# Linear attention and a routed feed-forward on one core: the state product and the normaliser product joined into 1152 columns, with the division moved to GpSimd

## The edit

The running sums of k move beside those of k x v, so that one VectorE product of 1152 columns and one reduction to 144 columns (`sums`, four buffers) replace the wide and the narrow pair. The multiplication by the inverse denominator moves from VectorE to GpSimd, with heads innermost, and the weights of v and of the output are permuted to match. TensorE's q, k and v matmul shares a bank with the sums of k, and its wait names the joined product of tile t in place of `zq`. The diff also shortens the inverse square root from 17 to 13 VectorE operations, and writes out the loops of all stages.

```diff
 def run_steps(eng, body, first, lo, hi, last, unroll, ring):
-    for s in range(first, lo):
+    for s in range(first, last):
         body(s, s % ring)
-    with eng.Fori(0, (hi - lo) // unroll) as i:
-        for s in range(lo, lo + unroll):
-            body(i * unroll + s, s % ring)
-    for s in range(hi, last):
-        body(s, s % ring)
...
-RSTD_STEPS = 17
+RSTD_STEPS = 13
...
+        trio = [ctx.enter_context(nc.psum_tensor(f"banks{3 * i}", [P, 1536], F32)) for i in range(2)]
-        ps_qkv = [bank[0], bank[1]]
-        ps_s = [pair[1], pair[2]]
+        ps_s = [trio[0][:, 0:KVW + D], trio[1][:, 0:KVW + D]]
+        ps_qkv = [trio[0][:, KVW + D:KVW + 4 * D], trio[1][:, KVW + D:KVW + 4 * D]]
...
# GpSimd, for tile t - 2, behind the outer products of tile t
+            def normalized(t, u):
+                pool.wait_ge(s_recip, t + 1)
+                at_least(pool, s_att_t, t - 1)
+                nc.gpsimd.tensor_tensor(att[:, u % 2, :]..., sums[:, u, 0:D]..., rden[:, u, :]..., ALU.mult)
...
# VectorE
-                    dve.wait_ge(s_z, t + 1)
-                    nc.vector.tensor_tensor(zq[:], ps_qkv[u % 2][:, 3 * D:4 * D], qk[:, u, 0:D],
-                                            ALU.mult).then_inc(s_chain, 1)
...
                     dve.wait_ge(s_s, t + 1)
                     nc.vector.tensor_tensor(
-                        prod[:].rearrange("p (h m d) -> p h m d", h=NH, m=HD),
+                        prod[:].rearrange("p (m c) -> p m c", c=D),
...
+                        ALU.mult).then_inc(s_prod, 1)
-                    nc.vector.tensor_tensor(att[:, 1 - u % 2, :]..., num[:]..., rden[:]..., ALU.mult)
-                    nc.vector.tensor_reduce(den[:], zq[:].rearrange("p (h d) -> p h d", h=NH), AX,
-                    nc.vector.tensor_reduce(num[:], prod[:].rearrange("p (n d) -> p n d", d=HD), AX,
+                    nc.vector.tensor_reduce(sums[:, u, :], prod[:].rearrange("p (n d) -> p n d", d=HD), AX,
...
# TensorE
-                    ins = nc.tensor.matmul(ps_qkv[u % 2][:, 3 * D:4 * D], upto[:], qk[:, u, D:2 * D],
-                                           start=True, stop=True)
+                    nc.tensor.matmul(ps_s[u % 2][:, Z0:Z0 + D], upto[:], kvq[:, u, K0:K0 + D], start=True, stop=True)
...
                 if live(t + 2, NT):
                     pe.wait_ge(s_xnT, t + 3)
-                    at_least(pe, s_chain, CH * t + Z_READ[odd])
+                    at_least(pe, s_prod, t + 1)
                     nc.tensor.matmul(ps_qkv[u % 2][:, 0:3 * D], ones_bf[:], bias_rows[:, 0:3 * D],
```

More of the change, by code:

```diff
@@ L61, in run_quads @@
     assert (hi - lo) % 2 == 0
[L62 to L69, removed]
+    for q in range(first, last):
         for k in range(4):
@@ L105, in rstd_steps @@
     yield series.done(tensor(t, mean_even, mean_odd, ALU.subtract))
-    yield series.done(tensor(ve, sq_even, sq_odd, ALU.add))
+    yield series.done(fused(out=ve, in0=sq_even, scalar=width * EPS, in1=sq_odd, op0=ALU.add, op1=ALU.add))
+    series.wait()
+    yield series.done(fused(out=t, in0=t, scalar=0.25, in1=t, op0=ALU.mult, op1=ALU.mult))
     yield series.done(tensor(mean2, mean_even, mean_odd, ALU.add))
     series.wait()
-    yield series.done(scalar(ve, ve, 1.0 / width, EPS, ALU.mult, ALU.add))
-    yield series.done(fused(out=t, in0=t, scalar=0.25, in1=t, op0=ALU.mult, op1=ALU.mult))
+    yield series.done(fused(out=ve, in0=ve, scalar=1.0 / width, in1=t, op0=ALU.mult, op1=ALU.add))
     series.wait()
-    yield series.done(tensor(ve, ve, t, ALU.add))
+    yield series.done(scalar(y.bitcast(I32), ve.bitcast(I32), -0.5, RSQRT_MAGIC, ALU.mult, ALU.add))
     series.wait()
-    yield series.done(scalar(t.bitcast(I32), ve.bitcast(I32), 1, None, ALU.logical_shift_right))
+    yield series.done(tensor(t, y, y, ALU.mult))
     series.wait()
[L117 to L124, removed]
+    yield series.done(tensor(t, t, ve, ALU.mult))
+    series.wait()
+    yield series.done(fused(out=t, in0=t, scalar=-10.0 / 3.0, in1=t, op0=ALU.add, op1=ALU.mult))
+    series.wait()
+    yield series.done(fused(out=y, in0=t, scalar=5.0, in1=y, op0=ALU.add, op1=ALU.mult))
+    series.wait()
+    yield series.done(tensor(t, y, y, ALU.mult))
+    series.wait()
+    yield series.done(fused(out=t, in0=t, scalar=-27.0 / 1024.0, in1=ve, op0=ALU.mult, op1=ALU.mult))
+    series.wait()
+    yield series.done(fused(out=rs, in0=t, scalar=0.5625, in1=y, op0=ALU.add, op1=ALU.mult))
     series.wait()
     yield fused(out=nm, in0=mean2, scalar=-0.5, in1=rs, op0=ALU.mult, op1=ALU.mult)
-RSTD_STEPS = 17
-BIAS_AT = 14
-NORMS_IN_STEP = (6, 6, 6)
+RSTD_STEPS = 13
+BIAS_AT = 10
+NORMS_IN_STEP = (5, 5, 4)
 ALLOC_STEPS = 17
@@ L219, in build @@
         rl = sb("rl", [P, 2, 2 * D])
-        qk = sb("qk", [P, 4, 2 * D])
         vv = sb("vv", [P, 2, CW])
@@ L223, in build @@
         carry = sb("carry", [P, CW])
-        kv = sb("kv", [P, 4, KVW])
-        zq = sb("zq", [P, D])
+        kvq = sb("kvq", [P, 4, KVW + 2 * D])
         den = sb("den", [P, NH])
-        rden = sb("rden", [P, NH])
-        prod = sb("prod", [P, KVW])
-        num = sb("num", [P, D])
+        rden = sb("rden", [P, 4, NH])
+        prod = sb("prod", [P, KVW + D])
+        sums = sb("sums", [P, 4, CW])
         att = sb("att", [P, 2, D])
@@ L279, in build @@
         token_i = sb("token_i", [P, ST], I32)
-        pair = [ctx.enter_context(nc.psum_tensor(f"banks{2 * i}", [P, 1024], F32)) for i in range(4)]
-        bank = [pair[i // 2][:, 512 * (i % 2):512 * (i % 2 + 1)] for i in range(8)]
+        trio = [ctx.enter_context(nc.psum_tensor(f"banks{3 * i}", [P, 1536], F32)) for i in range(2)]
+        last_two = ctx.enter_context(nc.psum_tensor("banks6", [P, 1024], F32))
+        bank = [trio[i // 3][:, 512 * (i % 3):512 * (i % 3 + 1)] for i in range(6)]
+        bank += [last_two[:, 0:512], last_two[:, 512:1024]]
         CHUNKS = [(0, 4), (4, 12), (12, NT)]
@@ L314, in build @@
         s_s = sem("state_summed")
-        s_chain = sem("attention_steps")
+        s_carry = sem("state_masked")
+        s_prod = sem("state_times_q")
+        s_sums = sem("head_sums_ready")
+        s_added = sem("carried_added")
+        s_den = sem("denominator_ready")
         s_recip = sem("denominator_inverted")
@@ L366, in build @@
         s_out = sem("output_stored")
-        CH = 6
-        Z_READ, S_READ = [2, 1], [3, 2]
+        Z0, K0, Q0 = KVW, KVW, KVW + D
         SN = RSTD_STEPS + 1
@@ L394, in _ @@
                 if c == 0:
-                    for n, w in enumerate((wq, wk, wv)):
+                    for n, w in enumerate((wk, wq, wv)):
                         sp.dma_start(w_qkv[:, n * D:(n + 1) * D], w).then_inc(s_w, 16)
@@ L430, in _ @@
             nc.gpsimd.iota(row_index_less[:], [[0, 1]], 1 - HD, 1, **whole)
-            nc.gpsimd.iota(head_start[:, 0:D].rearrange("p (h d) -> p h d", h=NH), [[HD, NH], [0, HD]], 0, 0, **whole)
-            nc.gpsimd.iota(head_start[:, D:CW], [[HD, NH]], 0, 0, **whole).then_inc(s_iota, 1)
+            nc.gpsimd.iota(head_start[:].rearrange("p (m h) -> p m h", h=NH), [[0, HD + 1], [HD, NH]], 0, 0,
+                           **whole).then_inc(s_iota, 1)
             nc.gpsimd.iota(row_start[:], [[0, 1]], 0, P, **whole).then_inc(s_iota, 1)
@@ L442, in step1 @@
                 pool.wait_ge(s_elu, 2 * (t + 1))
-                at_least(pool, s_att, t - 3)
-                nc.gpsimd.tensor_tensor(qk[:, u, :], ex[:, u % 2, :], rl[:, u % 2, :], ALU.add).then_inc(s_qk, 1)
+                at_least(pool, s_prod, t - 3)
+                at_least(pool, s_q_t, t - 3)
+                nc.gpsimd.tensor_tensor(kvq[:, u, K0:K0 + 2 * D], ex[:, u % 2, :], rl[:, u % 2, :],
+                                        ALU.add).then_inc(s_qk, 1)
                 pool.wait_ge(s_qk, t + 1)
                 pool.wait_ge(s_v, t + 1)
[L447 to L450, removed]
+                at_least(pool, s_s, t - 3)
+                k = kvq[:, u, K0:K0 + D].rearrange("p (o h d) -> p o h d", h=NH, o=1).to_broadcast([P, HD, NH, HD])
+                v = vv[:, u % 2, 0:D].rearrange("p (m h o) -> p m h o", h=NH, o=1).to_broadcast([P, HD, NH, HD])
+                nc.gpsimd.tensor_tensor(kvq[:, u, 0:KVW].rearrange("p (m h d) -> p m h d", h=NH, m=HD),
                                         k, v, ALU.mult).then_inc(s_kv, 1)
-            run_steps(pool, step1, 0, 4, 28, NT, 8, 4)
+            def normalized(t, u):
+                pool.wait_ge(s_recip, t + 1)
+                at_least(pool, s_att_t, t - 1)
+                nc.gpsimd.tensor_tensor(att[:, u % 2, :].rearrange("p (m h) -> p m h", h=NH),
+                                        sums[:, u, 0:D].rearrange("p (m h) -> p m h", h=NH),
+                                        rden[:, u, :].rearrange("p (o h) -> p o h", o=1).to_broadcast([P, HD, NH]),
+                                        ALU.mult).then_inc(s_att, 1)
+            for t in range(NT + 2):
+                if t < NT:
+                    step1(t, t % 4)
```

(77 more changed lines are left out.)

## The program it belongs to

```python
# x: (16, 256, 128), 16 heads of 8; 4096 tokens = 32 tiles of 128
q = elu(n(x) @ Wq + bq) + 1; k = elu(n(x) @ Wk + bk) + 1; v = n(x) @ Wv + bv     # n = layernorm
# for each batch row and head, over the 256 positions:
s = s + outer(k_i, v_i)              # 8 x 8 state of a head
z = z + k_i
value_i = (q_i @ s) / (q_i . z + 1e-06)
x = x + n(values @ Wo + bo)
# then: x = x + n(shared(n(x)) + the chosen one of 16 experts(n(x)))
```

## Where the time went without the edit

| quantity | value |
|---|---|
| median time (range) | 365.23 us (363.82 to 366.6) |
| profiled execution, its span | 364.09 us, 362.3 us |
| busy over the span: TensorE, VectorE, ScalarE, GpSimd | 75%, 82%, 52%, 53% |
| 80 to 100 us (stage 1): TensorE, VectorE, GpSimd busy of 20 us | 20.00, 19.67, 14.48 us |
| 180 to 200 us (stage 2): TensorE, VectorE busy of 20 us | 15.95, 17.55 us |
| 280 to 300 us (stage 3): TensorE, VectorE busy of 20 us | 18.94, 18.45 us |
| granted TensorE clock in these three stretches | 1.00, 0.91, 1.00 of full speed |

### Profiler output for the unedited kernel

How to read it: one execution, slowest core, us unless ns; L and a number is a source line. 1 busy time by engine, 2 the same in 40 slices (tenths; PEclk the granted TensorE clock), 3 DMA queues, 4 the chain that set the end, 5 groups by cost and what they waited for, 6 DMA issues and landing times.

```text
span 362.3 us, 7540 instructions
## 1 busy us (share of the span) xinstructions
PE 271.7 (75%) x1493; PEld 191.1 (53%) x1494; DVE 295.6 (82%) x1243; ACT 190.0 (52%) x573; POOL 192.4 (53%) x221
## 2 busy tenths in 40 slices
PE   0457899999999994828798787831999989999200
PEld 0213555565656552514575555520999988888100
DVE  4599899999999999896988978650379999999950
ACT  1623456565656541447556554212798978886000
POOL 5056376767677772200055444571006788887871
PEclk9989899999999997877989899995899999999755
DMA  4999950000000000000011111226950101100000
GB/s 126 317 423 344 348 166 2 3 0 0 0 0 0 0 0 1 0 0 0 3 61 59 59 55 49 74 90 204 356 165 15 32 28 34 36 33 32 25 5 0
DMA packets 20263, 28.45 MB, mean 79 GB/s; under 512 B 2285, under 2 KB 15476, under 8 KB 19856
## 3 DMA queue, kind: packets, MB, share of 16 engines
q1 hardware_dynamic: 16624, 21.57, 17.6%
q0 software_dynamic: 3040, 6.37, 5.1%
q10 hardware_dynamic: 576, 0.26, 0.3%
HBM read 15.57 MB, written 13.60 MB: 81 GB/s over the span
## 4 chain that ended last, share of the span: by engine, by line
PE 52%; DVE 24%; issue 8%; DMA 5%; POOL 3%; ACT 2%; DVEq 1%; SPq 1%; ACTq 0%; POOLq 0%
PE banks L1147 12%; PE banks L1026 12%; PE banks L1155 5%; PE banks L1049 5%; DMA rows<-in_x 4%; PE banks L1113 3%; PE banks L1141 3%; DVE scratch L122 2%; PE banks L1055 2%; POOL sorted_rows L475 2%; PE banks L1014 2%; DVE hT L831 1%; PE banks L1047 1%; PE banks L1070 1%; DVE prod L735 1%
## 5 line engine op out<-in xcount | busy, mean ns | idle before, releaser
L1026 PE MATMUL banks<-kv,upto 128*128 128x512 f32 x128 | 63.5, 620 | 1.3 <-POOL kv L450 1.3
L450 POOL TENSOR_TENSOR kv<-qk,vv 128x1024 f32<-128x1024 f32 x32 | 62.5, 1954 | 3.2 <-POOL qk L444 1.4
L1147 PE MATMUL banks<-xsT,w_now 128*128 128x128 f32 x376 | 54.5, 290 | 0.5 <-DVE hT_e L965 0.5
L491 POOL DMA_INDIRECT out<-rows,token_i x47 | 46.8, 996 | 11.4 <-issue 10.4
L444 POOL TENSOR_TENSOR qk<-ex,rl 128x256 f32<-128x256 f32 x32 | 23.3, 727 | 54.0 <-ACT ex L549 54.0
L1147 PEld LDWEIGHTS banks<-xsT,w_now 128*128 128x128 f32 x376 | 47.3, 197 | 2.5 <-issue 0.8
L475 POOL DMA_INDIRECT sorted_rows<-rows,slot_i x32 | 31.7, 990 | 30.5 <-DVE slot_i L821 22.5
L735 DVE TENSOR_TENSOR prod<-banks,qk 128x1024 f32<-128x1024 f32 x32 | 38.8, 1212 | 3.1 <-PE banks L1026 1.7
L757 DVE TENSOR_REDUCE num<-prod 128x128 f32<-128x1024 f32 x32 | 38.7, 1208 | 0.0
L965 DVE TENSOR_TENSOR hT_e<-silu_e,banks 128x256 f32<-128x256 f32 x47 | 19.6, 416 | 20.4 <-ACT silu_e L626 17.9
L485 POOL TENSOR_TENSOR rows<-rows,yn 128x128 f32<-128x128 f32 x40 | 18.5, 462 | 31.4 <-DVE yn L957 28.7
(11 more groups left out here) (153 smaller groups left out, 679.5 us busy)
## 6 DMA issues: line engine op xcount, KB each, us to landing
sorted_rows<-rows SPq DMA_DIRECT2D x3, 1950.0 KB, 12.0
rows<-sorted_rows SPq DMA_DIRECT2D x11, 520.0 KB, 5.9
w_exp<-in_gate_up SPq DMA_DIRECT2D x4, 1024.0 KB, 9.2
w_exp_down<-in_down SPq DMA_DIRECT2D x8, 256.0 KB, 8.6
out<-rows,token_i POOLq DMA_INDIRECT x47
rows<-in_x SPq DMA_DIRECT2D x1, 512.0 KB, 9.3
sorted_rows<-rows,slot_i POOLq DMA_INDIRECT x32
rows<-sorted_rows SPq DMA_DIRECT2D x1, 390.0 KB, 5.6
```

Of the source, the lines that this page charges most:

```text
L450: nc.gpsimd.tensor_tensor(kv[:, u, :].rearrange("p (h m d) -> p h m d", h=NH, m=HD), k, v, ALU.mult).then_inc(s_kv, 1)
L491: nc.gpsimd.indirect_dma_start(out=out_rows, out_offset=bass.IndirectOffsetOnAxis(ap=token_i[:, j - 1:j], axis=0), in_=rows[:, j - 1, 0:D] ...
L1026: ins = nc.tensor.matmul(ps_s[u % 2][:, cols], upto[:], kv[:, u, cols], start=True, stop=True)
L1147: ins = nc.tensor.matmul(ps_gue[u % 2][:, c * P:(c + 1) * P], w_now[:, u % 2, c * P:(c + 1) * P], xsT[:, u % 2, :], start=True, stop=True)
```

## A guess before measuring

The prediction took TensorE to set stage 1's end before, and a serial loop through the joined product after the change. It summed 365 + 36 - 12 to about 389 us, 8 times in 10 between 373 and 405.

## Measured

The edit cost 6.9% of the run time.

The changed kernel takes 388.82 us (median of ten runs, 387.04 to 391.58); the kernel before took 364.18 us beside it (median of ten). The ratio is 1.0688, with a 95% interval from 1.0641 to 1.0735: slower by about 7%.

A forecast was written before the change was run, and what follows sets the result against it.

The forecast's parts named there:

- The main cause: Stage 1: the q, k and v matmul of tile t+2 waits for tile t's joined product, making a serial loop; +36 us.
- The size of a tile: Stage 1: 1.92 us to the product, 1.37 for it, about 1.7 to the next running sums; about 5.0 against 3.64.
- How many tiles pay: Stage 1: some 27 tiles each take 1.35 us more, +36 us.
- What stands against the loss: Shorter inverse roots in setup, stages 2 and 3 and tail: 7 us; written-out loops and lighter VectorE late in stage 1: 5.
- The case on the other side: Stage 1: product overlaps TensorE work, tile near 3.5 us, roots and loops give 12 us: 352 us; faster by over 1%: 0.08.
- The clock: TensorE's new gaps could lower its granted clock and add to the forecast time; no size given.

## Review

### Why the prediction was right

The forecast was 389 us and the kernel took 388.82. The mechanism and the main terms were right; that the two numbers lie within 0.2 us is partly luck, since the runs themselves spread from 387.04 to 391.58 us.

- **The main cause.** The forecast said that the q, k and v matmul of tile t+2, which used to wait for the small normaliser product of tile t, would now wait for the joined product, which can start only after the running sums; the next running sums stand behind that matmul in TensorE's program, so the tile becomes a serial loop. That is what happened: in two consecutive tiles the running sums, the product, the q, k and v matmul and the next running sums each start only after the one before. A tile of stage 1 went from 3.64 to 5.03 us, and TensorE from 20.00 to 15.04 busy us in 20. With this wait alone put into the kernel before, the time was 397.64 us in place of 364.68; with the changed kernel's normaliser product taken out and made early, so that the matmul needn't wait for the wide one, the time was 353.33 us in place of 388.82. The wait alone is worth +33 us in the kernel before; the wait together with the joining of the product is worth +35 us in the changed one.
- **The size of a tile.** The forecast added 1.92 us from the running sums to the product, 1.37 for the product (1.22 us for 1024 columns, scaled to 1152) and about 1.7 from the matmul to the next running sums, with the signal: 5.0 us. The trace has 1.92, then 1.51 from the product's start to the matmul (the product itself takes 1.36), then 1.36 and 1.85 in turn to the next running sums, as every second tile has the carry matmuls: 5.03 us a tile on average. The number of matmuls in a tile is about the same as before; what is new is TensorE's idle time.
- **How many tiles pay.** The forecast counted 27 of the 32 at 1.35 us, +36 us, since in the last tiles VectorE is shared with the preparations of stage 2 and TensorE isn't full. Only 23 tiles pay in full: from the start of the fifth wide product to that of the 28th the time went from 83.60 to 115.42 us, 31.8 more, 1.38 a tile. The four tiles ahead of them add 2.4 us and the four behind them 0.4, which makes the 34.6 us by which stage 1 grew. Behind the 28th the wait costs something too, but the shorter inverse root hides it: those four tiles took 25.83 us in the kernel before, 23.84 with the shorter root alone, 23.43 with the split product and 26.27 in the changed kernel.
- **What stands against the loss.** The forecast took off 7 us for the shorter inverse root and 5 us for written-out loops and a lighter VectorE. In the kernel before, the root alone gave 8 us (by the 95% interval, 5 to 9) and the loops alone 6 (3.5 to 8). The changed kernel with the split product is 11.4 us faster than the kernel before (364.68 - 353.33; 8 to 12), where the forecast had 12. No run has the joined reduction and GpSimd's division alone, and the intervals of the totals are too wide to tell whether these two bring anything. In the 23 steady tiles of stage 1 they bring nothing: with the split product VectorE is busy 18.60 us in 20, with the written-out loops alone 19.51, and the 23 tiles take 82.83 and 82.85 us, because TensorE is full in both. In the first four tiles the run with the split product is 2.2 us shorter than the kernel before (17.59 and 19.76 us); the cause of that is not shown.
- **The case on the other side** was priced at 352 us, for a tile near 3.5 us, with a product that doesn't hold TensorE up, and gains of 12 us elsewhere. In the changed kernel the product did hold TensorE up. The kernel with the split product has a tile of 3.62 us and took 353.33 us, so the price was sound.
- **The clock.** The forecast named a lower granted clock as a risk of the new gaps. It didn't come in the steady part of stage 1: from 40 to 160 us, with TensorE busy 15.04 of every 20 us, the granted clock stayed at 1.00, the 2.4 GHz level.

The matmul writes columns 128 to 511 of the PSUM bank (a bank is one third of the 1536 columns of `trio`; PSUM is the memory that matmuls write to) whose columns 0 to 127 the product reads, so the two don't touch the same columns. The Trainium skill, in "PSUM — Partial Sum Buffer", section "PSUM bank collisions raise a hardware error", says that two engines must be kept apart on one bank and the same 32 partitions even when their columns differ. By that the wait can't simply be dropped; no run here tried it. Sharing the bank is not new and is not by itself what costs: before the change the normaliser's sums stood beside the q, k and v columns too, and they still do in the run of 353.33 us. What costs is that the joined product reads them only when the wide sums are ready, and so holds the bank that long.

### What to carry to other kernels

When two operations are joined, look at what was released by the end of the earlier, smaller one: the joined operation releases it only when its last input has come and its last column is read. Here 128 columns held a bank that a full TensorE needed next, and reading them together with 1024 that came later cost 1.4 us a tile; reading them early on their own took one operation of 0.28 us on an engine with room (VectorE, busy 18.60 us in 20). And look at which engine is full before work is taken from another one: in the steady tiles of stage 1, 0.9 us less VectorE work in 20 brought nothing (82.83 us for 23 tiles against 82.85), because TensorE was full.

### What the runs showed of the hardware

Short VectorE operations on operands in SBUF (the memory that holds all tiles outside PSUM) sometimes take until a GpSimd operation has ended. In the kernel before, VectorE's timeline has, late in stage 1:

```profile
137.60 0.17 DVE L115 TENSOR_SCALAR scratch<-scratch 128x4 int32<-128x4 int32 x1
137.80 1.80 DVE L117 TENSOR_SCALAR scratch<-scratch 128x4 int32<-128x4 int32 x1
```

and GpSimd's timeline:

```profile
137.62 1.95 POOL L450 TENSOR_TENSOR kv<-qk,vv 128x1024 f32<-128x1024 f32 x1
```

Two operations of the same kind on 4 columns take 0.17 and 1.80 us; the second ends at 139.60, just after GpSimd's outer products at 139.57. It is no single case: in the trace of the kernel before, all 24 of the inverse root's operations on 4, 8 or 20 columns that the timeline shows singly and that took over 0.4 us ended 0.01 to 0.04 us after a GpSimd operation. The changed kernel shows the same for an operation of the shorter root, in the timelines of VectorE and of GpSimd:

```profile
175.41 1.82 DVE L115 SCALAR_TENSOR_TENSOR scratch<-scratch 128x4 f32<-128x4 f32 x1
```

```profile
175.24 1.97 POOL L447 TENSOR_TENSOR kvq<-kvq,vv 128x1024 f32<-128x1024 f32 x1
```

The first ends at 177.23, the second at 177.21. The wide product, which has one of its two inputs in PSUM, keeps its 1.36 us beside GpSimd's outer products (79.31 us, beside those from 78.40 to 80.37). The Trainium skill, "SBUF — State Buffer", section "Who interferes with whom", tells of a pair of ports that VectorE and GpSimd share and that one of them holds for a whole instruction; the ends of these operations agree with that. No run here took GpSimd's operation away to test it.
